# Layer-norm steps of the coupling layer moved into the last round of the attention ahead of it

### What does this kernel compute?

```python
x = x + jnp.tanh(g_xattn[0]) * _L0_xattn_ref(_layernorm(x, axis=-1), ctx_768, mask_BxS2_bf1, ...)
x = x + jnp.tanh(g_ffn[0]) * _L0_ffn_ref(_layernorm(x, axis=-1), ...)
...
def _layernorm(x, axis=-1, eps=1e-05):
    m = jnp.mean(x, axis=axis, keepdims=True)
    v = jnp.var(x, axis=axis, keepdims=True)
    return (x - m) / jnp.sqrt(v + eps)
...
def _L0_ffn_ref(x, ...):
    global_context = x.mean(axis=1, keepdims=True)
    gf = _global_net(global_context, gc_w1, gc_b1, gc_w2, gc_b2, gc_w3, gc_b3)
    out = x
    for _ in range(NUM_CYCLES):
        tf = _coupling_net(out, cn_w1, cn_b1, cn_w2, cn_b2, cn_w3, cn_b3, cn_w4, cn_b4)
        ...
        out = out + coupling * _twist(out)
    return out
```

### What was edited?

In the last round of the first attention, and in its closing list, steps are put in that take the statistics and write the normalised rows of phase 1, chunk by chunk; the order of the other steps stays. VectorE and GpSimd do the same instructions as before for each. TensorE, ScalarE and VectorE no longer wait for `phase_over` ahead of phase 1; GpSimd and the DMA queue still do. VectorE still raises it at the end of phase 0, now behind the normalised rows of chunk 3.

```diff
@@ EACH, 0:
                 ("norm", -1, 2), ("norm", -1, 3), ("yT", 2), ("max", 1, 0, 1), ("stats", 3), ("rem", 0),
                 ("max", 1, 1, 0), ("tail", -2), ("proj", 2), ("turn back", -1), ("max", 1, 1, 1), ("scores", 0, 1),
+                ("next stats", -3), ("next normal", -3),
                 ("max", 1, 2, 0), ("av", 0, 0), ("max", 1, 2, 1), ("scores", 0, 2), ("max", 1, 3, 0), ("av", 0, 1),
                 ("max", 1, 3, 1), ("scores", 0, 3), ("normal", 3), ("norm", 0, 0)],
@@ LAST, 0:
-                ("norm", 3, 1), ("av", 3, 2), ("av", 3, 3), ("norm", 3, 2), ("norm", 3, 3), ("tail", 2),
-                ("turn back", 3), ("tail", 3)],
+                ("norm", 3, 1), ("next stats", 1), ("av", 3, 2), ("next normal", 1), ("av", 3, 3), ("norm", 3, 2),
+                ("norm", 3, 3), ("tail", 2), ("next stats", 2), ("turn back", 3), ("next normal", 2), ("tail", 3),
+                ("next stats", 3), ("next normal", 3)],
@@ TensorE, ScalarE and VectorE, each ahead of its phases
-                if p in (1, 3, 4):
+                if p in (3, 4):
                     pe.wait_ge(phase_over, p)
@@ GpSimd
                     if L == 0:
-                        norm(p)
                         clear(2, 1)
@@ VectorE
             def coupling(p):
                 v = ph[p]
-                x_norm(p)
                 dve.wait_ge(w_loaded[p], 16 * len(loads[p]))
```

### What does the profiler show before the change?

The page is one execution under the profiler, slowest core; times in us unless marked ns, Lnnn a source line. Parts: engine busy times, 40 slices in busy tenths (PEclk is TensorE's granted clock), DMA queues, the critical chain, the costliest instruction groups (busy, mean ns, idle before and its releaser), DMA issues.

```text
span 1335.3 us, 19939 instructions
## 1 busy us (share of the span) xinstructions
PE 1205.5 (90%) x7169; PEld 763.1 (57%) x7171; DVE 687.5 (51%) x1989; ACT 470.8 (35%) x903; POOL 290.7 (22%) x370
## 2 busy tenths in 40 slices
PE   4999979999999964799999799994799999999996
PEld 2544544334667822555556499994445456666663
DVE  5566445468555586676666522223645874222224
ACT  1055434443222174125444133331465531222220
POOL 4200011011200003121013522222431343222220
PEclk9699999999999986879989599998899999999998
DMA  9995020001000010000001866765000033444436
GB/s 242 267 274 172 1 57 3 0 1 63 1 1 1 1 36 0 2 20 2 1 17 52 280 201 214 214 202 180 15 1 1 33 113 121 150 154 150 157 112 201
DMA packets 107774, 124.09 MB, mean 93 GB/s; under 512 B 16834, under 2 KB 92222, under 8 KB 107678
## 3 DMA queue, kind: packets, MB, share of 16 engines
q1 hardware_dynamic: 100686, 103.93, 26.9%
q0 software_dynamic: 6992, 18.88, 3.8%
HBM read 73.93 MB, written 48.86 MB: 92 GB/s over the span
## 4 chain that ended last, share of the span: by engine, by line
PE 81%; DVE 7%; ACT 3%; issue 3%; POOL 3%; DMA 2%; SPq 1%; POOLq 0%; DVEq 0%; ACTq 0%
PE bank L1237 8%; PE bank L852 6%; PE bank L1271 5%; PE bank L778 5%; PE bank L1280 5%; PE bank L872 5%; PE bank L913 4%; PE bank L1063 3%; PE bank L916 3%; PE bank L1312 3%; PE bank L761 2%; PE bank L719 2%; PE bank L1020 2%; PE bank L925 2%; PE bank L955 2%
## 5 line engine op out<-in xcount | busy, mean ns | idle before, releaser
L1237 PE MATMUL bank<-scratch 128*128 128x320 f32 (+3 forms) x480 | 149.9, 468 | 0.0
L2114 DVE TENSOR_REDUCE scratch<-bank 128x2 f32<-128x308 f32 x256 | 103.8, 470 | 58.9 <-PE bank L852 58.5
L1391 ACT ACTIVATE scratch<-bank 128x512 f32<-128x512 f32 x192 | 99.1, 602 | 64.9 <-PE bank L879 48.1
L1237 PEld LDWEIGHTS bank<-scratch 128*128 128x128 f32 (+1 forms) x480 | 85.3, 181 | 55.1 <-issue 22.8
L1759 POOL TENSOR_SCALAR rstd<-mv 128x4 f32<-128x4 f32 x36 | 9.2, 254 | 474.3 <-DVE mv L1895 460.7
L2628 DVE TENSOR_TENSOR scratch<-scratch,bank 128x320 f32<-128x320 f32 (+3 forms) x60 | 31.4, 525 | 152.5 <-PE bank L1237 152.3
L852 PE MATMUL bank<-scratch 32*128 32x308 f32 x512 | 81.2, 516 | 3.8 <-DVE scratch L2114 1.7
L2611 DVE TENSOR_TENSOR scratch<-bank,weights 128x512 f32<-128x512 f32 x39 | 27.0, 692 | 103.1 <-PE bank L1271 103.1
L1271 PEld LDWEIGHTS bank<-scratch 128*128 128x128 f32 x624 | 77.4, 195 | 2.7 <-issue 0.8
L1271 PE MATMUL bank<-scratch 128*128 128x128 f32 x624 | 77.8, 279 | 0.4 <-ACT scratch L1581 0.4
L872 PE MATMUL bank<-scratch 32*128 32x512 f32 x384 | 74.3, 626 | 1.0 <-ACT scratch L1453 0.7
(11 more groups left out here) (392 smaller groups left out, 2244.2 us busy)
## 6 DMA issues: line engine op xcount, KB each, us to landing
scratch<-in_L_ffn_W SPq DMA_DIRECT2D x47, 512.0 KB, 4.0
x_slots<-zeros SPq DMA_DIRECT2D x1, 17680.0 KB, 78.5
scratch<-y_back SPq DMA_DIRECT2D x16, 512.0 KB, 8.0
scratch<-in_L_ffn_w_gate SPq DMA_DIRECT2D x16, 352.0 KB, 3.1
scratch<-in_L_ffn_w_up SPq DMA_DIRECT2D x16, 352.0 KB, 4.0
x_slots<-zeros SPq DMA_DIRECT2D x1, 5200.0 KB, 95.4
scratch<-x_slots SPq DMA_DIRECT2D x39, 130.0 KB, 3.0
y_back<-zeros SPq DMA_DIRECT2D x1, 4352.0 KB, 38.4
```

Of the source, the lines that this page charges most:

```text
L1237: last = pe.matmul(bk[0:fn, 0:n], w[s][:, k, m * P:m * P + fn], moving(k), start=k == 0, stop=k == DK - 1)
L1391: act.activation(v["PT"][:, n % 2, j, :], bk[:], ACT.Exp, scale=float(v["hd"]) ** -0.5).then_inc(RP.read, 1)
L2114: dve.tensor_reduce(v["mx"][:, TPC * c + t, r, 2 * m:2 * m + 2], bk[:, 0:2 * M].rearrange("p (e k) -> p e k", k=M), AX.X, ALU.max)\
```

### How fast was the old version?

| | |
|---|---|
| device time, median of 3 (lowest to highest) | 1336.54 us (1334.33 to 1337.14) |
| the profiled execution: its time, its span | 1337.3 us, 1335.3 us |
| busy, whole span: TensorE / VectorE / ScalarE / GpSimd | 90% / 51% / 35% / 22% |
| share of TensorE in the chain that ended last | 81% |
| first attention ends (phase 0's last addition to `X`) | 191.9 us |
| first product of the coupling network starts | 199.7 us |
| mean granted TensorE clock, whole span | 0.942 |

### What happened to the run time?

New time over old: 0.9942, so faster.

The changed kernel took 1329.75 us in the median of five executions (1323.84 to 1332.93 us), the kernel before 1336.58 us in the median of five (1334.33 to 1337.14 us). The ratio is 0.9942 with a 95% interval of 0.9928 to 0.9957, a gain of 7.8 us (5.7 to 9.6 us, the ratio times 1336.58 us). When both were run again, the ratio was 0.9941 (0.9922 to 0.9961), 1326.98 us against 1335.09 us. The five executions of the changed kernel lie further apart than the five of before (9.1 against 2.8 us); in the second set that does not show (4.9 us in four executions against 5.6 us in 27). The table of profiles shows two stretches that differ between executions.

What follows compares the result with a forecast made beforehand. TensorE was taken to bound the kernel on both sides of the attention-coupling boundary; 6.0 us of stop, 2.5 us of product and about 1.0 us of transposes, 9.5 us together, gave 1327.0 us, between 1324.5 and 1330.5 us.

Steps and rivals of the forecast that it cites:

- the stop is VectorE's work and not the barrier: Between attention and coupling: TensorE idles 6.0 us while VectorE adds the last tail, passes the barrier, takes statistics, normalises one chunk.
- 6.0 us of stop: Between the attention's last output product and the next phase's first transposes: TensorE's idle time, 6.0 us, would be removed.
- 2.5 us of product: First coupling product: with the clock staying up it takes 3.70 us instead of 6.22, saving 2.5 us.
- 1.0 us of transposes: First transposes of the coupling phase, 1.95 us at clock 0.50: with the clock staying up, about 1.0 us saved.
- the steps added to VectorE fit beside the attention: End of attention: chunk 0's steps fall in 12.1 us of VectorE idle time, chunk 1's fit into 5.5 us left.
- the last turn back: End of attention: this step on TensorE should wait for nothing or for a few tenths of a us.
- VectorE's waits for GpSimd: Attention, slower case: in-order waits delay its normalisations, up to 6 us per chunk, 24 us in all, ending at 1351 us; slower 0.02.
- what follows is bound by TensorE and carries the whole gain to the end: After the boundary: TensorE bounds the rest, so the 9.5 us gained there reach the kernel's end.

### Why was the prediction right, and what its size left out?

**The main cause.** The changed kernel is faster because TensorE no longer stands still between the first attention and the coupling layer. From the start of the attention's last output product to the second coupling product it took 20.3 us before (20.5 us in a second profile) and 10.8 us after, in both profiles: 9.5 us less. When the stop of the kernel before was instead filled with transposes that nothing reads, 3.3 us of that were gained there: they are the clock, which otherwise falls to 0.50 in the stop and makes the first coupling product take 6.2 us instead of 3.7. The other 6.2 us are in the main the stop itself, 6.0 us in which TensorE waited for VectorE to make the first normalised rows.

**Point by point.**
- That the stop is VectorE's work and not the barrier: right. With the barrier's waits taken out alone the kernel took 1334.03 us beside 1335.09 us, the same within its interval, and TensorE stood for 5.8 us, 6.0 us before. With the barrier's waits out and only the first chunk's rows made early the stop was gone.
- The sum, 6.0 us of stop, 2.5 us of product and 1.0 us of transposes, 9.5 us together: measured 9.46 us at that place.
- That the steps added to VectorE fit beside the attention: right. VectorE was busy for 6.1 of 9 us where it had been for 3.5 (2.9 in a second profile of the kernel before, whose attention lies at nearly the same times), the last turn back, which needs VectorE's result, had 1.4 us to spare, and from its first query products to its last output product the attention took 153.85 us against 153.77 us. VectorE's waits for GpSimd, 1.5 us at each of the first two chunks, held the attention up no more than that.
- That what follows is bound by TensorE and carries the whole gain to the end: right up to the third attention, 346 us on in every profile, and in part beyond. There TensorE stops again and its clock falls; in some executions it comes back later, and the stretch takes 11.9 us instead of 8.7 us. The unaltered change showed both. The long one was seen in three of four profiles with the first steps early, in none of the four others. Were it so in three of four executions, the gain would shrink by 2.4 us, from 9.5 to 7.1 us; 7.8 and 7.9 us were measured in the medians' comparisons. This is argued from eight profiles, not shown: whether arriving some 10 us earlier makes the long stretch likelier, or whether it was chance, stays open. It is not the whole account either, as in every altered kernel less arrived than the boundary had gained: 2.0 us (0.7 to 3.2) of 3.3 with the stop filled, whose profile has the short stretch, 5.3 us (3.2 to 7.5) of 8.9 with the first chunk alone early, 2.1 us (0.3 to 4.1) of 5.9 with the steps early and the barrier kept.
- The time: 1327.0 us forecast; 1329.75 us measured, 1326.98 us when the two kernels were run again, both inside 1324.5 to 1330.5 us. The step that was mis-sized is the last one: 9.5 us were put at the end of the kernel in full, where 7.8 us (5.7 to 9.6) arrive. That the second median falls on the forecast is luck in part: the kernel before, run beside it, was at 1335.09 us, some 1.5 us below where the forecast had started.

**What the profile of the change alone would have said wrongly.** Its span is 12.3 us shorter. 2.7 us of that are there ahead of any changed step, where the first query products took 3.65 us instead of 6.26. Run again, the kernel before showed 3.65 us too, and a span only 9.6 us longer than that of the change.

**What the barrier is worth once the steps are early.** With the waits for the barrier put back, behind the attention's last addition, the kernel took 1332.38 us, and 3.6 us of the 9.5 us at the boundary were lost: 1.6 us of standing still, 1.7 us on the first coupling product, for which the clock fell, and 0.2 us on the transposes. The clock had been expected to stay up. The whole gain needs both parts of the change; the barrier costs nothing measurable while the rows come late, and over a third of what the boundary gains when they come early.

**What chunk 0 is worth.** With its steps alone moved, 8.9 of the 9.5 us were there at the boundary, and the kernel took 1329.77 us beside 1335.52 us, 5.3 us less (3.2 to 7.5). So the other moved steps are worth 0.55 us at the boundary; what they are worth at the end is not resolved.

### What carries over to other kernels?

Where one phase of a kernel hands over to the next, look for the engine that bounds both and for what it stands still for. Move the first piece of the next phase's preparation into idle time of the engine that does it, and take away any barrier that would then become the last wait; here the first piece brought nearly all of what the boundary gained. Price the stop with the slower clock behind it, from products of one size on both sides, and compare two executions of the same kernel before reading a difference of 3 us off two profiles.

### What was not expected of the hardware?

- With the barrier kept, TensorE stood for 1.64 us behind the last output product, made its transposes and waited another 0.82 us for ScalarE's copies, and the clock fell (0.59 from 191 to 195 us). With only the wait for the copies there, 0.80 us in the changed kernel, it stayed at 1.00.
- The return of the clock moves between executions of one kernel, at the program's start and at the third attention, and the late return costs about 3 us each time (6.26 against 3.65 us for the same query products, 11.9 against 8.7 us for the start of the third attention). The Trainium skill, "TensorE: Matmul & The Clock Gate", section "What's actually happening", says that the window over which activity is watched runs freely and doesn't reset when the kernel starts, so that the point of return varies. The varying return agrees with it; that the window is the reason, no run here shows.
- At the program's start the record of the clock doesn't show it. The windows of the kernel before and of the same kernel run again, in the stretch in which the first took 6.26 us and the second 3.65 us for the same products, both have 1.00. Just ahead of it, two products of the keys (L739) took 1.32 us in the first and 0.71 us in the second; at the third attention the same two lengths went with recorded clocks of 0.50 and 1.00. For each kernel the products, then the window:

```profile
30.97 1.32 PE bank L739 x2
...
32.00:35.00 3.00, 3.00 (x5) 1.23 (x5) 1.96 (x4) 0.00 (x0) 2.90 (x7) 1.00 1.09 275
```

```profile
29.77 0.71 PE bank L739 x2
...
32.00:35.00 3.00, 2.31 (x9) 0.77 (x11) 2.05 (x5) 1.19 (x2) 2.82 (x8) 1.00 1.10 295
```

There the duration of a product of known size tells the clock, and the clock's column doesn't. That TensorE ran at the lower level there is read from these lengths, not recorded.
